# The cross-attention set-up, the tile loop and the front of the first self attention, rewritten in an eight-core transformer kernel

## The chip, the cores and the metric

The program runs on all 8 cores of one Trainium2 chip, one launch, no exchange between cores. Each core has TensorE (matmuls), VectorE, ScalarE and GpSimd beside it, and SyncE, which issues transfers. The time is that of the slowest core in microseconds (us). Each core writes 512 of the 4096 output tokens, but it works through all four batches (4096 tokens, 32 tiles of 128) until the row maxima of the first self attention are known, since the roundings there need maxima over the whole tensor.

## The reference

Four layers, with D = 320 features and a context of 4 batches of 64 tokens of 192 features. The first two matter here:

```python
# layer 0: 8 heads of 40; three groups of 16 context tokens, each with a softmax of its own
q = _heads(hidden_states @ w_q, n_heads)
z_anat = _attend(q, _heads(anat_tok @ w_k, n_heads), _heads(anat_tok @ w_v, n_heads), scale)
z_dis = _attend(q, _heads(dis_tok @ w_k_dis, n_heads), _heads(dis_tok @ w_v_dis, n_heads), scale)
z_delta = _attend(q, _heads(delta_tok @ w_k_dis, n_heads), _heads(delta_tok @ w_v_dis, n_heads), scale)
z = ANAT_GATE * z_anat + DIS_GATE * z_dis + DELTA_SCALE * z_delta
x = merged(z) @ w_out + b_out + residual
# layer 1: 20 heads of 16, operands rounded to 8 bits by a maximum over the whole tensor
q = fq_sym(x @ Wq); k = fq_sym(ctx @ Wk); v = fq_sym(ctx @ Wv)
w = fq_zero(softmax(q k^T * dh ** -0.5))
out = (w v) @ Wo + bo
```

Layer 1 does this first with the normalised x as its own context (the first self attention), then with the real context, then a feed-forward part. Layers 2 and 3 use the context once each.

## The kernel before

The program is a row of stages. In each, every engine has a list of instructions in the order written, and semaphores alone set the order between engines. A stage has blocks, and all engines meet at a block's end.

**Set-up of layer 0** (`layer0`, first block). The context projections of all three later layers come first (`ContextProjections`, L1743 keys and L1748 values; the values use a doubled copy of the context so that one call fills 128 rows). Then K and V of layer 0 (L245), which ScalarE copies to SBUF and GpSimd and VectorE spread over a block-diagonal form (L202); then two folds: queries' weights by keys, `wqk` (L254), and values by the out projection, `vwo` (L263). Features run in chunks of 128, 128 and 64, `CHUNKS`. The ring of PSUM banks has four; each call waits for the copy four back.

**Tile loop of layer 0** (second block). One tile of 128 tokens per step: TensorE turns the weighted exponentials of tile n-2 (L345), makes the scores of tile n (L336), three calls of 384 columns, the last one with 64 rows, and the output of tile n-3 (L353). VectorE weighs tile n-1 (ending in L404), centres tile n, adds tile n-3 to X (L410) and takes statistics of tile n-4. ScalarE makes exponentials and copies the turned ones. xT comes by two transfers a tile.

**Front of the first self attention** (`project_qkv`). Groups of two tiles: VectorE normalises, TensorE transposes (L740), ScalarE applies gain and shift, and TensorE makes five 256-column outputs of queries and keys and one 320-column output of values a tile. Rows 0 to 255 of the features are L760; the last 64 rows stand twice, at partitions 0 and 64, and two outputs' calls on them (L766) follow each other. VectorE takes absolute maxima, `qkv_steps` makes scales from them.

**Row maxima** (`row_maxima`). A first chunk of queries is rounded by VectorE, the others by GpSimd, and stored in three bf16 parts; stacks of 48 rows come back. For each of 640 (head, tile) pairs TensorE makes 128 x 1024 scores in two calls (L952), VectorE reduces them (L963), and ScalarE takes the exponentials and their sum (L969). PSUM holds four such tiles. GpSimd rounds the values at the end.

**End of the second cross attention** (`rounded_values`): probabilities of 8 tiles come back from DRAM, VectorE rounds them, TensorE transposes (L2261) and multiplies.

## Time and profile before

| | us |
|---|---|
| median of 3 runs (lowest to highest) | 2652.12 (2651.62 to 2703.8) |
| the profiled execution, its own time | 2652.16 |
| its span on the slowest core | 2650.4 |
| spans of the eight cores | 2642.1 to 2650.4 |
| granted TensorE clock, mean | 0.795 to 0.797 |
| busy: TensorE, VectorE, ScalarE, GpSimd | 2192.6, 1864.8, 1741.3, 427.4 |

The profile is one execution on the slowest core. PE is TensorE's matmuls, PEld its weight loads, DVE VectorE, ACT ScalarE, POOL GpSimd, SPq SyncE's issue of transfers. Matmul ends are modelled; starts and pitches are what to read. The clock is a share of 2.4 GHz, 0.50 is 1.2 GHz. An f32 call counts as two matmul instructions, called pieces here.

### The profile page before, as it was taken

What the parts mean: (1) busy time and instruction counts of PE and PEld (TensorE: products, weight loads), DVE (VectorE), ACT (ScalarE), POOL (GpSimd) and SP (SyncE); (2) the same over time, 40 slices, a digit from 0 to 9 for tenths busy, and PEclk for the clock granted to TensorE, in tenths of its full rate; (3) what the DMA queues carried; (4) which work ended last, traced back from release to release, by engine and by line L of the source; (5) the groups of instructions that cost most, each with busy time, mean ns of one, the idle gap of its engine ahead of it and who ended that gap; (6) DMA issues with size and microseconds to landing.
All of it is one profiled execution on the core that took longest, in us unless ns stands there. A gap on an engine that the chain in (4) does not pass through costs nothing. (4 is left out here: it accounts for less than half of the span.)

```text
span 2650.4 us, 26588 instructions; the slowest of 8 cores (2642.1 to 2650.4 us)
## 1 busy us (share of the span) xinstructions
PE 2192.6 (83%) x8620; PEld 836.0 (32%) x8620; DVE 1864.8 (70%) x2678; ACT 1741.3 (66%) x2689; POOL 427.4 (16%) x421
## 2 busy tenths in 40 slices
PE   6999895799999999995889999988543898797696
PEld 3455673111111111111123434344302346322444
DVE  0288332899999999996779989997597212682514
ACT  1122442899999999997999999998194213264302
POOL 1012001401211125000001010100294002222001
PEclk9999997555555555557999999999756898798898
DMA  5011200321111121021221122321015100512100
GB/s 157 13 38 30 100 1 16 64 48 38 20 46 40 28 52 37 15 36 31 42 33 34 33 53 38 61 37 29 3 77 152 32 0 14 112 31 76 40 0 11
DMA packets 62721, 113.91 MB, mean 43 GB/s; under 512 B 11323, under 2 KB 47227, under 8 KB 57563
## 3 DMA queue, kind: packets, MB, share of 16 engines
q1 hardware_dynamic: 62455, 112.08, 18.6%
q8 instruction: 69, 1.13, 0.2%
q14 instruction: 69, 0.57, 0.1%
q10 hardware_dynamic: 128, 0.13, 0.0%
HBM read 78.14 MB, written 26.12 MB: 39 GB/s over the span
## 5 line engine op out<-in xcount | busy, mean ns | idle before, releaser
L952 PE MATMUL s1m_ps_rows<-s1m_mks,s1m_mqs 48*128 48x512 bf16 x1280 | 658.8, 617 | 105.7 <-DMA s1m_mks<-ints 41.6
L963 DVE TENSOR_REDUCE s1r_ntops<-s1m_ps_rows 128x1 f32<-128x1024 f32 x640 | 724.1, 1210 | 24.6 <-PE s1m_ps_rows L952 24.6
L969 ACT ACTIVATE s1m_ps_rows<-s1m_ps_rows,s1r_ntops 128x1024 f32<-128x1024 f32 x640 | 696.4, 1088 | 30.1 <-DVE s1r_ntops L963 30.1
L1313 ACT ACTIVATE s1a_w<-s1a_ps_keys 128x1024 f32<-128x1024 f32 x640 | 593.5, 1124 | 19.6 <-PE s1a_ps_keys L1224 14.9
L1328 DVE TENSOR_SCALAR s1a_wq<-s1a_w 128x1024 bf16<-128x1024 f32 x640 | 436.4, 706 | 72.9 <-ACT s1a_w L1313 70.6
L1224 PE MATMUL s1a_ps_keys<-s_arena 128*128 128x512 bf16 x1280 | 375.1, 385 | 32.8 <-ACT s1a_w L1313 22.9
L952 PEld LDWEIGHTS s1m_ps_rows<-s1m_mks,s1m_mqs 48*128 48x128 bf16 x1280 | 82.4, 107 | 681.7 <-ACT s1m_ps_rows L969 617.7
L1238 PE MATMUL s1a_ps_z<-s1a_wq,s1a_vs 128*32 128x512 bf16 x1280 | 128.1, 391 | 33.7 <-DVE s1a_zs L1334 19.5
L1224 PEld LDWEIGHTS s1a_ps_keys<-s_arena 128*128 128x128 bf16 x1280 | 91.1, 98 | 192.9 <-ACT s1a_w L1313 117.7
L969 ACT ACTIVATION_READ_ACCUMULATOR s1m_ps_rows<-s1m_ps_rows,s1r_ntops 128x1 f32 x640 | 123.3, 193 | 0.0
L2634 DVE TENSOR_REDUCE s2a_halves<-s2a_ps_m 128x1 f32<-128x512 f32 x160 | 99.5, 683 | 32.2 <-PE s2a_ps_m L2496 31.6
L1666 DVE SCALAR_TENSOR_TENSOR f_inner<-f_ps_a,w_b,f_act_g 128x512 f32<-128x512 f32 x30 | 22.5, 751 | 130.1 <-ACT f_act_g L1639 130.1
L1639 ACT ACTIVATE f_act_g<-f_ps_g,w_b 128x512 f32<-128x512 f32 x30 | 20.6, 687 | 120.7 <-PE f_ps_a L1601 120.7
L2599 ACT ACTIVATE s2a_w<-s2a_ps_s 128x1024 f32<-128x1024 f32 x80 | 77.3, 1020 | 31.5 <-PE s2a_ps_s L2512 31.5
L784 ACT ACTIVATE s1q_xT<-s1q_ps_t,s1x_shift,s1x_gain 128x128 f32<-128x128 f32 x96 | 36.9, 455 | 89.1 <-PE s1q_ps_t L740 89.1
L2185 PE MATMUL k1s_ps_s<-s_arena,k1s_q_int 128*128 128x512 bf16 (+1 forms) x96 | 43.4, 544 | 61.6 <-ACT k1s_q_int L2197 61.6
L895 POOL TENSOR_SCALAR s_arena<-s_arena,s_inv 128x1024 f32<-128x1024 f32 x19 | 21.2, 1117 | 428.8 <-DMA ints<-s1m_stage 418.8
L1238 PEld LDWEIGHTS s1a_ps_z<-s1a_wq,s1a_vs 128*32 128x32 bf16 x1280 | 33.2, 92 | 172.8 <-issue 81.2
L364 ACT ACTIVATE s_arena<-s_arena 128x384 f32<-128x384 f32 x32 | 16.8, 524 | 100.7 <-DVE s_arena L392 100.7
L760 PE MATMUL s1q_ps<-s1q_xT,s1x_wqk 128*128 128x256 f32 x320 | 79.9, 398 | 3.0 <-ACT s1q_xT L784 1.7
L336 PE MATMUL l_ring<-s_arena 128*128 128x384 f32 (+1 forms) x192 | 77.5, 526 | 3.9 <-DMA s_arena<-in_xT_dram 3.9
L1159 POOL COPY s1a_vs<-s_arena 128x512 bf16<-128x512 bf16 x20 | 16.9, 844 | 379.4 <-PE s1a_ps_z L1238 376.3
(313 smaller groups left out, 3003.8 us busy)
## 6 DMA issues: line engine op xcount, KB each, us to landing
s_arena<-ints SPq DMA_DIRECT2D x40, 384.0 KB, 13.5
ints<-s1m_stage SPq DMA_DIRECT2D x12, 768.0 KB, 8.0
s1m_mqs<-ints SPq DMA_DIRECT2D x20, 384.0 KB, 5.4
s1m_mks<-ints SPq DMA_DIRECT2D x20, 384.0 KB, 6.9
s1x_X<-in_x_dram SPq DMA_DIRECT2D x4, 1280.0 KB, 15.9
x<-s1x_X SPq DMA_DIRECT2D x4, 1280.0 KB, 10.2
s_arena<-s1a_zs SPq DMA_DIRECT2D x80, 64.0 KB, 5.4
exps<-k1s_e SPq DMA_DIRECT2D x8, 640.0 KB, 3.0
```

Source lines behind the costliest of these rows:

```text
L336: last = nc.tensor.matmul(ps_s[:, j, 0:W], xT[j][0:kc, c, :], wqk[0:kc, c, ds(n // TB, 1), :], start=c == 0, stop=c == 2)
L760: nc.tensor.matmul(out, left(slice(0, P), c), right(slice(0, P), c), start=c == 0, stop=False)
L952: last = nc.tensor.matmul(ps[:, m % 4, c * 512:(c + 1) * 512], qs[n % 2][:, h, t * P:(t + 1) * P], ks[n % 2][:, h, c * 512:(c + 1) * 512], ...
L963: dve.tensor_reduce(ntops[:, m:m + 1], ps[:, m % 4, :], AX_X, ALU.max, negate=True).then_inc(topped, 1)
L969: act.activation(ps[:, m % 4, :], ps[:, m % 4, :], ACT.Exp, bias=ntops[:, m:m + 1], accum_out=sums[:, m:m + 1]).then_inc(exped, 1)
L1224: last = nc.tensor.matmul(ps_s[:, m % SB, a * 512:(a + 1) * 512], ks[n % 2][:, h, kt * P:(kt + 1) * P], qs[n % 2][:, h, qh * 512:(qh + 1) ...
L1238: last = nc.tensor.matmul(ps_z[32 * h:32 * h + 32, :], vs[:, n % 2, h, kt, :], wq[:, (2 * step + h // 2) % 6, (h % 2) * 512:(h % 2 + 1) * ...
L1313: act.activation(w[:, n % 4, :], ps_s[:, n % SB, :], ACT.Exp).then_inc(exped, 1)
L1328: dve.tensor_scalar(wq[:, n % 6, :], w[:, n % 4, :], MAGIC, MAGIC, ALU.add, ALU.subtract).then_inc(rounded, 1)
L2185: last = nc.tensor.matmul(ps_s[:, n % 2, c * 512:c * 512 + nh * CK], q_int[0:kc, n % 2, c, :], kblk[0:kc, c, n // TB, 0:nh, :].rearrange(" ...
L2599: act.activation(w[:, 2 * (kt % 2) + p, :], ps_s[:, p, :], ACT.Exp, scale=float(DH) ** -0.5).then_inc(exped, 1)
L2634: dve.tensor_reduce(halves[:, g % 2].rearrange("p n a -> p (n a)")[:, m:m + 1], bank["half", n], AX_X, ALU.max).then_inc(h_topped, 1)
```

## The change

It has six parts, and all other stages stay as they are.

1. Layer 0's set-up works in four chunks of 80 features (two heads each). Operands with fewer rows than 128 have the rest filled with zeros by GpSimd. VectorE spreads K and V straight from PSUM. A fold of `wqk` is one call for all batches; a fold of `vwo` is four calls onto 32 output rows each. ctxT and the V weights are issued on ScalarE's queue, and the prologue no longer waits for ctxT.
2. Set-up and tile loop are one block. Scores are made for two tiles at a time into a ring of four banks: four calls on whole rows, then two calls on the last 64 rows, at partitions 0 and 64.
3. Only layer 1's context projections stay in the set-up. Values are made by calls of 64 output rows, without the doubled copy. Those of layers 2 and 3 (`LaterContext`) move into the stage of `rounded_values`, ahead of its first transpose.
4. `project_qk`: groups of four tiles, outputs of 512 columns, and no values. The turned x is kept where the values were.
5. The values are made in `row_maxima`: 12 tiles before the first row, then one after every 16 rows. VectorE takes their maxima, three ahead of the rows, five after row 448.
6. The stacks of `row_maxima` have 128 rows, of which 80 are zeros, set by four memsets on VectorE.

```diff
+            for v in range(2):
+                pe.wait_ge(kv_filled, 5)
+                pe.wait_ge(kv_loaded if v == 0 else c_loaded, 64)
+                if v == 0:
+                    pe.wait_ge(context.tokens_loaded, 32)
+                for ch in range(C0):
+                    if n >= 4:
+                        pe.wait_ge(k_blocked, n - 3)
+                    for i in range(2):
+                        for c in range(2):
+                            tokens = nc.ctxT[:, c, :].rearrange("p (b a k) -> p a b k", b=B, k=KG0)[:, token_blocks[i]]
+                            last = nc.tensor.matmul(group_cols(bank_of(n)[0:R0, 0:G0 * B * KG0], i),
+                                                    wkv[2 * v + i][:, c, ch * R0:(ch + 1) * R0], tokens, start=c == 0, stop=c == 1)
                     last.then_inc(projected, 1)
                     n += 1
...
+            for m in range(3):
+                for ch in range(C0):
+                    pe.wait_ge(copied, n - KV - 3)
+                    nc.tensor.matmul(bank_of(n)[:, 0:W], wqT[:, ch, m * P:(m + 1) * P], kblk[:, ch].rearrange("p a k -> p (a k)"),
+                                     start=True, stop=True).then_inc(projected, 1)
+                    n += 1
+            pe.wait_ge(v_blocked, C0)
+                for g in range(G0):
+                    pe.wait_ge(copied, n - KV - 3)
+                    for ch in range(C0):
+                        last = nc.tensor.matmul(ring[ch * HW:(ch + 1) * HW, n % 4, 0:D], vblk[:, ch, g * B + b, :], wo[:, ch, :],
+                                                start=True, stop=True)
...
+            def scores(n, k, j):
+                if j:
+                    return
+                p = k % 2
+                pe.wait_ge(xT_loaded[p], 48 * (k // 2 + 1))
+                if n >= 4:
+                    pe.wait_ge(centred, n - 2 + 2)
+                for i in range(2):
+                    for c in range(2):
+                        nc.tensor.matmul(ps_s[:, (n + i) % 4, 0:W], xT[:, p, c, i * P:(i + 1) * P], wqk[:, c, n // TB, :],
+                                         start=c == 0, stop=False)
+                for i in range(2):
+                    half = slice(64 * i, 64 * i + 64)
+                    nc.tensor.matmul(ps_s[:, (n + i) % 4, 0:W], x3[half, p, :], wqk[half, 2, n // TB, :], start=False,
+                                     stop=True).then_inc(scored, 1)
...
+            def whole_rows(o):
+                s, k = divmod(o, QKC)
+                if k == 0:
+                    pe.wait_ge(made, G * (s + 1))
+                if o >= RING:
+                    pe.wait_ge(copied, o - RING + 1)
+                for c in range(2):
+                    nc.tensor.matmul(ps[:, o % RING, :], wqk[:, c, k * P:(k + 1) * P], main_rows(turned_x, G * s, G, c),
+                                     start=c == 0, stop=False)
+            def rest_rows(o, half):
+                s, k = divmod(o, QKC)
+                r = slice(64 * half, 64 * half + 64)
+                nc.tensor.matmul(ps[:, o % RING, :], wqk[r, 2, k * P:(k + 1) * P], x3[r, s % 2, :], start=False,
+                                 stop=True).then_inc(projected, 1)
...
+            for j in range(OUTS // 2):
+                for i in range(2):
+                    whole_rows(2 * j + i)
+                    n = turns(j, i)
+                    if n is not None:
+                        turn(n)
+                for i in range(2):
+                    rest_rows(2 * j + i, i)
...
+VALUES_AHEAD, VALUES_EVERY = 12, 16
+def row_jobs():
+    first = [("value", n) for n in range(VALUES_AHEAD)]
+    for m in range(BH * TB):
+        first.append(("row", m))
+        n, left = divmod(m, VALUES_EVERY)
+        if left == VALUES_EVERY - 1 and VALUES_AHEAD + n < NT:
+            first.append(("value", VALUES_AHEAD + n))
+    return first
...
-    qs = [st.sb(f"mqs{j}", [rows, GH, S], BF16) for j in range(2)]
-    ks = [st.sb(f"mks{j}", [rows, GH, S], BF16) for j in range(2)]
+    qs = [st.sb(f"mqs{j}", [P, GH, S], BF16) for j in range(2)]
+    ks = [st.sb(f"mks{j}", [P, GH, S], BF16) for j in range(2)]
...
+            def values(n, q):
+                bank = ps[:, q % RING, 0:D]
+                for c in range(2):
+                    nc.tensor.matmul(bank, vall[:, n, c * P:(c + 1) * P], wv.tile[:, c, :], start=c == 0, stop=False)
+                for half in range(2):
+                    r = slice(64 * half, 64 * half + 64)
+                    last = nc.tensor.matmul(ps[r, q % RING, 0:D], vall[r, n, 2 * P:D], wv.tile[r, 2, :], start=False, stop=True)
...
+                for stack in (qs[j], ks[j]):
+                    dve.memset(stack[:].rearrange("p a s -> p (a s)").bitcast(F32), 0.0).then_inc(padded, 1)
...
+            def value_tops(i):
+                dve.wait_ge(v_copied, VT * (i + 1))
+                dve.tensor_reduce(v_tops[:, i:i + 1], vall[:, VT * i:VT * i + VT, :].rearrange("p t n -> p (t n)"), AX_X,
+                                  ALU.max, apply_absolute_value=True).then_inc(v_topped, 1)
...
+                if m == T * (NG - 6):
+                    for i in range(ahead_tops, NT // VT):
+                        value_tops(i)
+                    dve.wait_ge(v_topped, NT // VT)
+                    dve.tensor_reduce(v_most[:], v_tops[:], AX_X, ALU.max).then_inc(v_step, 1)
...
+            for q, (what, n) in enumerate(work):
+                if what == "value":
+                    act.wait_ge(v_made, n + 1)
+                    act.activation(vall[:, n, :], ps[:, q % RING, 0:D], ACT.Copy).then_inc(v_copied, 1)
+                else:
+                    act.wait_ge(topped, n + 1)
+                    act.activation(ps[:, q % RING, :], ps[:, q % RING, :], ACT.Exp, bias=ntops[:, n:n + 1],
+                                   accum_out=sums[:, n:n + 1]).then_inc(exped, 1)
...
+def context_values(nc, bank, w, b):
+    for a in range(2):
+        for c in range(2):
+            last = nc.tensor.matmul(bank[a * CK:(a + 1) * CK], nc.ctxT[:, c, b * CK:(b + 1) * CK], w[:, c, :],
+                                    start=c == 0, stop=c == 1)
...
+    def products(self, pe):
+        pe.wait_ge(self.loaded, self.total)
+        pe.wait_ge(self.filled, 4)
+        for i in range(2):
+            bank = self.ps[:, i, :]
+            for m in range(3):
+                context_keys(self.nc, bank[:, m * CK:(m + 1) * CK], self.w[i][0], m, CK)
+            context_values(self.nc, bank[:, 3 * CK:3 * CK + D], self.w[i][1], 0).then_inc(self.made, 1)
...
             pe.sem_inc(turned, 2)
+            later.products(pe)
```

TensorE's list at the fold of `wqk` in the set-up, before: each output waits for a free bank and takes a 384-column call and two shorter ones on the other heads, three times over for the row chunks.

```order
L254 MATMUL l_ring<-s_arena 128x384 [waits l0_copied]
L254 MATMUL l_ring<-s_arena 128x3x64
L254 MATMUL l_ring<-s_arena 128x3x32
L254 MATMUL l_ring<-s_arena 64x384 [waits l0_copied]
L254 MATMUL l_ring<-s_arena 64x3x64
L254 MATMUL l_ring<-s_arena 64x3x32
L263 MATMUL l_ring<-s_arena 128x320 [waits l0_copied,l0_v_blocked]
L263 MATMUL l_ring<-s_arena 128x320 x2
```

The same place after the change, TensorE from the last context values to the first output of `vwo`:

```order
L1819 MATMUL l_ring<-s_arena,ctxT 64x320 x3
L294 MATMUL l_ring<-s_arena 128x384 [waits l0_copied,l0_k_blocked,l0_w_loaded]
L294 MATMUL l_ring<-s_arena 128x384 [waits l0_copied] x11
L302 MATMUL l_ring<-s_arena 32x320 [waits l0_copied,l0_v_blocked]
L302 MATMUL l_ring<-s_arena 32x320 x3
```

36 calls became 12, and the 36 calls of the second fold became 48 of 32 rows. Right behind the last of them the scores follow (L319), which wait for the copies and for xT, with no end of a block between.

TensorE's list in the tile loop, before, one tile:

```order
L345 MATMUL l_ps_t<-ident,s_arena 128x128 [waits l0_turn_copied,l0_weighted]
L345 MATMUL l_ps_t<-ident,s_arena 128x128 x2
L336 MATMUL l_ring<-s_arena 128x384 [waits l0_centred,l0_xT_loaded1]
L336 MATMUL l_ring<-s_arena 128x384 x2
L353 MATMUL l_ps_o<-s_arena 128x320 [waits l0_added,l0_turn_copied]
L353 MATMUL l_ps_o<-s_arena 128x320 x2
```

And after, two tiles:

```order
L331 MATMUL l_ps_t<-ident,s_arena 128x128 [waits l0_turn_copied,l0_weighted]
L331 MATMUL l_ps_t<-ident,s_arena 128x128 x2
L319 MATMUL l_ring<-s_arena 128x384 [waits l0_centred,l0_xT_loaded0]
L319 MATMUL l_ring<-s_arena 128x384 x3
L323 MATMUL l_ring<-s_arena 128x384 x2
L339 MATMUL l_ps_o<-s_arena 128x320 [waits l0_added,l0_turn_copied]
L339 MATMUL l_ps_o<-s_arena 128x320 x2
```

The six score calls of two tiles stand between one turn and one out; the next turn and out follow with no scores between.

TensorE's list among the row maxima, after (L1010 and L1013 are a value tile, L1022 a row):

```order
L1022 MATMUL s1m_ps_rows<-s1m_mks,s1m_mqs 128x512 [waits s1m_m_exped]
L1022 MATMUL s1m_ps_rows<-s1m_mks,s1m_mqs 128x512
L1010 MATMUL s1m_ps_rows<-s1m_wv,s_arena 128x320 [waits s1m_m_exped]
L1010 MATMUL s1m_ps_rows<-s1m_wv,s_arena 128x320
L1013 MATMUL s1m_ps_rows<-s1m_wv,s_arena 64x320 x2
```

A value tile takes a place in the ring of four like a row; before, the rows alone stood there.

## Rows read from the trace of the kernel before

**Rows 1.** Stretches: busy us (x instructions) of PE, PEld, DVE, ACT, POOL, clock, DMA, GB/s.

```profile
0.00:119.30 119.30, 92.39 (x252) 48.78 (x252) 13.33 (x27) 19.79 (x52) 15.46 (x27) 0.99 0.33 89
119.30:264.50 145.20, 141.09 (x480) 77.80 (x480) 115.27 (x288) 32.21 (x64) 27.61 (x32) 0.97 0.13 35
...
269.00:437.00 168.00, 160.19 (x768) 118.75 (x768) 56.72 (x96) 69.54 (x208) 0.00 (x0) 0.97 0.12 40
437.00:474.70 37.70, 0.00 (x0) 0.00 (x0) 7.55 (x22) 1.28 (x1) 19.64 (x15) 0.50 0.28 70
474.70:1198.00 723.30, 658.84 (x1280) 82.40 (x1280) 722.22 (x639) 720.96 (x1275) 131.29 (x105) 0.50 0.18 37
...
2009.80:2060.00 50.20, 23.92 (x208) 15.78 (x208) 30.78 (x47) 14.66 (x24) 11.26 (x11) 0.77 0.73 218
```

**Rows 2.** Timeline, set-up: start us, us, engine, line, op, out<-in, count [idle before].

```profile
11.84 0.59 SPq L118 DMA_DIRECT2D s_arena<-in_L_w_k_dram  x1
...
15.78 6.76 PE L1743 MATMUL l_ring<-ctxT,s_arena 128*128 128x256 f32 x12 [15.78 <-DMA s_arena<-in_L_Wv_dram]
...
22.46 10.98 PE L1748 MATMUL l_ring<-s_arena 128*128 128x320 f32 x16
...
25.30 0.44 ACT L1761 ACTIVATE s_arena<-l_ring 128x320 f32<-128x320 f32 x1 [2.35 <-PE l_ring L1748]
...
45.37 14.87 PE L245 MATMUL l_ring<-ctxT,s_arena 128*128 128x64 f32 x48
...
67.56 23.85 PE L254 MATMUL l_ring<-s_arena 128*128 128x384 f32 x72 [7.33 <-DVE s_arena L202]
...
91.34 24.15 PE L263 MATMUL l_ring<-s_arena 128*128 128x320 f32 x72
...
119.35 8.66 PE L336 MATMUL l_ring<-s_arena 128*128 128x384 f32 x12 [3.85 <-DMA s_arena<-in_xT_dram]
```

**Rows 3.** Timeline of one tile of the tile loop.

```profile
208.22 0.52 PEld L345 LDWEIGHTS l_ps_t<-ident,s_arena 128*128 128x128 f32 x3
...
208.68 0.49 DVE L410 TENSOR_TENSOR s_arena<-l_ps_o,s1x_X 128x320 f32<-128x320 f32 x1 [0.52 <-PE l_ps_o L353]
...
208.81 2.29 PE L336 MATMUL l_ring<-s_arena 128*128 128x384 f32 x6
...
210.82 0.56 DVE L404 TENSOR_TENSOR s_arena<-s_arena,l_gated 128x384 f32<-128x384 f32 x1
...
211.03 1.88 PE L353 MATMUL l_ps_o<-s_arena 128*128 128x320 f32 x6
...
212.49 0.52 PEld L345 LDWEIGHTS l_ps_t<-ident,s_arena 128*128 128x128 f32 x3
```

**Rows 4.** Timeline of one group of two tiles, front of the self attention.

```profile
285.35 3.32 PEld L760 LDWEIGHTS s1q_ps<-s1q_xT,s1x_wqk 128*128 128x128 f32 x16 [0.59 <-ACT s1q_xT L784]
...
288.70 0.47 PEld L740 LDWEIGHTS s1q_ps_t<-ident,s1q_xn 128*128 128x128 f32 x3
...
289.33 0.73 PEld L766 LDWEIGHTS s1q_ps<-s1q_xT,s1x_wqk 64*128 64x128 f32 x8 [0.17 <-issue]
...
290.39 0.73 PEld L760 LDWEIGHTS s1q_ps<-s1q_xT,s1x_wqk 128*128 128x128 f32 x4 [0.33 <-issue]
...
295.25 3.32 PEld L760 LDWEIGHTS s1q_ps<-s1q_xT,s1x_wqk 128*128 128x128 f32 x16 [0.59 <-ACT s1q_xT L784]
```

**Rows 5.** Timeline: eight row maxima on VectorE; ahead, one reduction over 1280 elements.

```profile
68.50 1.47 DVE L1776 TENSOR_REDUCE ctx_tops<-s_arena 128x1 f32<-128x1280 f32 x1
...
559.50 9.13 DVE L963 TENSOR_REDUCE s1r_ntops<-s1m_ps_rows 128x1 f32<-128x1024 f32 x8
```

**Rows 6.** Timeline: eight f32 pieces on four column strips; then a window late in the program.

```profile
2341.25 1.06 PE L2523 MATMUL s2a_ps_z<-s2a_w,s2a_vs 128*32 128x512 f32 x8
...
2461.00:2464.00 3.00, 1.35 (x3) 0.68 (x4) 1.65 (x2) 1.46 (x2) 0.00 (x0) 1.00 0.00 0
```

**Rows 7.** Timeline: TensorE's first transpose of the rounded second cross attention's end.

```profile
2028.41 2.31 PE L2261 MATMUL k1a_ps_p<-identb,k1a_wq 128*128 128x128 bf16 x20 [31.78 <-DMA k1a_bo<-in_L_bo_dram]
```

More of the change, by code:

```diff
@@ L379, in _ @@
             dve.wait_ge(gates_set, 3)
-            dve.wait_ge(x_loaded, 64)
+            dve.wait_ge(blk_filled, 2)
+            for n in range(KV):
+                dve.wait_ge(projected, n + 1)
+                spread_heads(dve, (kblk, vblk)[n // C0], bank_of(n), n % C0).then_inc((k_blocked, v_blocked)[n // C0], 1)
+            dve.wait_ge(copied, NJ)
+            context.round_first(dve)
+            dve.sem_inc(centred, 2)
+            dve.sem_inc(added, 2)
             def spread(t):
@@ L729, in _ @@
                     largest(s - 2)
-            largest(QKV_GROUPS - 1)
+            largest(QK_GROUPS - 1)
+        @block.gpsimd
+        def _(pool):
+            for n in range(NT):
+                s, i = divmod(n, G)
+                pool.wait_ge(made, n + 1)
+                for half in range(2):
+                    rows, cols = slice(64 * half, 64 * half + 64), slice(i * P + 64 * half, i * P + 64 * half + 64)
+                    last = pool.tensor_copy(turned_x[rows, n, 2 * P:D], x3[rows, s % 2, cols])
+                last.then_inc(kept, 1)
         @block.tensor
@@ L815, in qkv_steps, with _ @@
     with nc.Block() as block:
+        @block.sync
+        def _(sp):
+            load_rows_twice(sp, wv.tile, wv.dram, wv.loaded)
         @block.vector
@@ L837, in _, with __init__ @@
         def _(pool):
-            pool.wait_ge(step, 6)
-            pool.partition_all_reduce(all_three[:], three[:], P, RMAX).then_inc(whole, 1)
+            pool.wait_ge(step, 5)
+            pool.partition_all_reduce(all_two[:], two[:], P, RMAX).then_inc(whole, 1)
+class ValueWeights:
+    total = 48
+    def __init__(self, st, dram):
+        self.tile, self.dram, self.loaded = st.sb("wv", [P, 3, D]), dram, st.sem("wv_loaded")
 def load_stack(sp, stack, first, parts, g, loaded):
@@ L1724, in load @@
+        self.loaded, self.tokens_loaded, self.filled, self.step, self.whole = (st.sem("ctx_" + s) for s in (
+            "loaded", "tokens_loaded", "filled", "step", "whole"))
     def load(self, sp):
-        for tiles, drams in zip(self.w, self.names):
-            for tile, dram in zip(tiles, drams):
-                load_rows(sp, tile, dram, self.loaded, D, CCHUNKS)
-    def double(self, pool):
-        for c, (_, rows) in enumerate(CCHUNKS):
-            src = self.nc.ctxT[0:rows, c, :].rearrange("p (b k) -> p b k", b=B).unsqueeze(2)
-            pool.tensor_copy(self.twice[0:rows, c], src.broadcast_to([rows, B, 2, CK])).then_inc(self.doubled, 1)
-        pool.memset(self.vblk[:], 0.0).then_inc(self.doubled, 1)
@@ L1752, in copies @@
[L1752 to L1762 removed]
+        for tile, dram in zip(self.w, self.drams):
+            load_rows(sp, tile, dram, self.loaded, D, CCHUNKS)
@@ L2100, in finish, with ahead @@
             e = RowsBack(st, Ed)
-            probability_step(nc, st, sums[:], small, nc.context.dkv[:, 1:2], e.load_first)
-            rounded_values(nc, A, st, sums, self.zscale, e, following)
+            later = LaterContext(nc, st, A)
+            def ahead(sp):
+                e.load_first(sp)
+                later.load(sp)
+            probability_step(nc, st, sums[:], small, nc.context.dkv[:, 1:2], ahead)
+            rounded_values(nc, A, st, sums, self.zscale, e, following, later)
 class RowsBack:
@@ L2271, in _ @@
             act.sem_inc(copied, 2)
+            later.copies(act)
             def copy(n, k, j):
@@ L2282, in _ @@
         def _(pool):
+            later.fill(pool)
             tail.pad(pool)
```

550 lines of the change are left out of this document (270 added, 280 removed).

## The prediction

> **What bounds the kernel now.** I read the stretches first [rows 1], then the order of time inside each [rows 2 to 5]. Each of the five stretches that the change touches ends on another engine. In the first cross attention's set-up (0 to 119.3 us) TensorE is the only engine with much to do, 92.4 us. In its tile loop (119.3 to 264.5) TensorE is busy 141.1 of 145.2 us and VectorE 115.3. In the front of the self attention (269 to 437) TensorE is busy 160.2 of 168. Then come 37.7 us in which TensorE does nothing. In the row maxima (474.7 to 1198) VectorE and ScalarE are both full, 722.2 and 721.0 of 723.3 us, and TensorE runs at a granted clock of 0.50 although it is busy 658.8 us. So work taken from TensorE pays before 437 us, is free between 437 and 474.7, and work added after that costs what it takes of VectorE and ScalarE.
>
> The clock column reads 0.99 over the set-up [rows 1], but the matmuls say otherwise: 16 pieces of 320 columns take 10.98 us, 0.69 each, at 22 us, and 72 such pieces 24.15 us, 0.335 each, after 91 us [rows 2]. So TensorE runs at 1.2 GHz first and at 2.4 later, and the clock is a term of its own. (Each f32 call is two pieces in these counts.)
>
> **Set-up of the first cross attention.** Before: first scores at 119.35 us [rows 2]. After, TensorE's list is: 32 narrow K and V calls (64 pieces), 6 context key calls, 16 context value calls 64 wide, 12 wqk folds and 48 vwo folds 32 wide (96 pieces), and then the scores, with no end of a block and no cold load between.
> - Start: 15.78 us before, behind 12 weight loads. Eight of these now come later or from ScalarE's queue, 0.55 us of issue each as an estimate from the one shown (0.59) and its shorter twin [rows 2], and the prologue's wait for ctxT (1.6 us) goes: 15.8 - 4.4 - 1.6 = 9.8 us.
> - Narrow calls: 48 pieces took 14.87 us, 0.31 each; 64 give 19.8 at most. Their weights are 80 wide and not 128, so I take 17.6; at 2.4 GHz 10. VectorE's eight spreads of 384 elements (0.56 us, as the centring there) hide behind them, since the ring has four banks.
> - Context keys: as before, 6.8 us (12 pieces, 6.76).
> - Context values: 32 pieces. One after the other they cost 22 us at 1.2 GHz (0.69) and 10.7 at 2.4 (0.335). Eight pieces on four column strips took 1.06 us [rows 6], 0.13 each, which is 4.2 us. Two strips lie between: 7.6.
> - wqk folds: 24 pieces in place of 72 that took 23.85 us. Six such pieces take 2.22 us at 2.4 GHz (208.81 to 211.03 in [rows 3]): 24 x 0.37 = 8.9; at 1.2 GHz 24 x 0.72 = 17 (12 took 8.66 [rows 2]).
> - vwo folds: 96 pieces on four strips in place of 72 that took 24.15. At 0.13 less the narrower 320 columns 8 us; ScalarE's 12 copies of 0.44 plus hand-over, some 7, hide under them. Without overlap 32.
>
> Sum 9.8 + 17.6 + 6.8 + 7.6 + 8.9 + 8 = 58.7; scores start near 60, **59 us earlier**. Bounds: all at 1.2 GHz with little overlap 91 (28 gained), all fast 43 (76 gained). VectorE's rounding of the context is queued ahead of the first centring, but ends before it: its wait for the all-reduce now starts at 42 us. X needs to be there only for the first add.
>
> **The tile loop.** A tile now costs TensorE a turn 0.59 (208.22 to 208.81), scores 2.22 and out 1.46 (211.03 to 212.49): 4.27 us [rows 3]. A pair's scores become four whole-row calls and two 64-row calls at once, five calls' time for six: 5 x 0.74 = 3.7 us for 4.44. TensorE alone would then need 3.9 a tile. But the pair is one block in TensorE's order, ahead of out(n-3). From a turn to the end of that out is 0.59 + 3.7 + 1.46 = 5.75; VectorE's add starts 0.46 later (208.22 to 208.68) and its weigh, behind add and stat, ends 2.70 after that (210.82 + 0.56 - 208.68), and the turn two tiles on waits for that weigh. 5.75 + 3.16 = 8.9 a pair, 4.46 a tile: the chain costs more than the engine gains. 31 x 0.19 = +6 us, less 4 for the first scores, which find a fast clock (12 pieces in 8.66 before): **+2 us**, from -16 (no chain, 3.9 a tile) to +8.
>
> At both ends of the 64-row calls the weight loads stand idle for 0.17 and 0.33 us, marked "issue" [rows 4]. The Trainium skill, "TensorEngine Tiling (Array Packing)", Key Properties, has it that changing the tiling mode drains TensorE; by that each pair still pays its switches, and 3.7 would be nearer 4, +0.15 us a tile.
>
> **Front of the self attention.** Two tiles take 9.90 us (285.35 to 295.25), 16 times: 158.4. After: 20 pairs of outputs, each 8 pieces of 512 columns and one concurrent pair of halves. 16 pieces of 256 columns take 3.35 us, so 8 of 512 take 3.35; the halves take 1.06 (289.33 to 290.39) for the same columns; a turn 0.63 [rows 4]. 20 x 4.41 + 32 x 0.63 = 108.4, plus 2.5 for two more turns before the first product: 110.9, **47 us less**. ScalarE (69.5 us busy before) and VectorE (56.7) stay below that [rows 1]. Halves that don't overlap would take 17 of it back.
>
> **Twelve value tiles ahead.** TensorE is idle in that gap, 29 us of it in the block where they stand. One is three call times: 2.0 us fast (3 x 0.67), 4.1 slow (3 x 1.38). The engine has been idle and starts slow: two slow and ten fast, 28 us. **Nothing**, while the cover holds; all slow they end 20 us late. The four memsets on VectorE fall in its idle time before the first load.
>
> **Twenty value tiles among the rows.** VectorE's pitch is 9.13 / 8 = 1.14 us [rows 5]. Each value takes ScalarE a copy of 0.44: 8.8 us. With fast pieces the slot's value (2.0), next row (0.5) and reduce (1.14) take 3.7 with hand-overs, against three rows in flight, 3.4: 0.3 x 20 = 6. VectorE's five late reductions over 1280 elements cost 1.47 each [rows 5], 7.4, less one row of slack: 6. **+21 us.** GpSimd's value rounding moves from 991 to about 1075 us, and still ends before the rows do.
>
> **Later context.** Its 12 narrow and 8 wide calls now stand ahead of TensorE's first transpose, which starts at 2028.41 [rows 7], and need 9 (fast) to 18 us (slow) from about 2024 on. Behind them wait the transposes, ScalarE's copies and so VectorE's third tile. The stretch is full of transfers (share 0.73 [rows 1]), which go on meanwhile: **+6 us**, 0 to +13.
>
> **Sum.** 2650.4 - 59 + 2 - 47 + 21 + 6 = 2573.4 us of span. The profiled execution took 2652.16, 1.8 more than its span, and the median of the runs is 2652.12, the same: **2575 us**, 2.9% faster.
>
> **Rivals.**
> 1. TensorE stays at 1.2 GHz among the rows. For it: 720 us at 0.50 with 48-row operands, busy 91%. Against: the operands become 128 rows, and at 2461 to 2464 us the clock was 1.00 with TensorE busy 1.35 of 3 us [rows 6]. A value then holds its slot for 4.1 + 1.0 + 1.14 - 3.4 = 2.8 us beyond its cover, 56 in place of 15: +41, 2616 us; with late values ahead up to 2636. Half the time slow: 2595. The Trainium skill, "TensorE: Matmul & The Clock Gate", Part 1, ties the clock to how busy the engine is and its LDWEIGHTS step says that row count doesn't matter for time; by that the padding would change nothing, and this case would hold. The trace disagrees so far as TensorE busy 91% was given 0.50. Chance 0.22, and 0.12 for the half.
> 2. The set-up stays slow, as its first 45 us of matmuls did: 31 us fewer, 2606. Chance 0.10.
> 3. The chain in the tile loop doesn't bind: 18 us more, 2557. Chance 0.12.
> 4. Slower than before: a row of maxima gets dearer because 128-row pieces hold TensorE above the pitch. TensorE needs some 1.0 of 1.14 us now; were a piece over 0.57 us, every row would grow. At 1.26 us a row, 640 x 0.12 = 77 eats the whole gain; above that it is slower, 2660 at 1.27. Against it: the 16 pieces that took 10.98 us have 128 and 64 rows by turns and one pitch [rows 2]. Chance 0.02.
>
> The forecast case (2560 to 2595) keeps 0.42. The range is 2548 to 2622: it takes in rival 3, rival 2 and the middle of rival 1. Two per cent, about what a measurement here tells from no change, is 2599 us. Below it lie the forecast, rival 3, most of the half-slow case and parts of the others: 0.70; within 0.28; slower 0.02.
>
> **What would show it.** First scores near 60 us; a pair of tiles every 8.9 us; the front in 115 to 122 us; rows starting 35 to 39 us after the front ends; a granted clock near 1.00 among the rows and 20 gaps of ScalarE well under 1 us; TensorE's first transpose of the later stage some 5 to 8 us late. It is wrong if the clock among the rows stays 0.50, or if 80-wide and 32-wide pieces don't run as priced.

## The result

The changed kernel takes 2559.98 us (median of 4 executions, 2554.11 to 2609.93; the profiled one 2554.49, span 2552.4 us), the kernel before 2651.87 in the same session. The ratio is 0.966, with a 95% interval of 0.961 to 0.971. Measured once more beside the last experiments it was 2554.77 us, ratio 0.9625 (0.9612 to 0.9638). In some executions of most kernels here one half of the chip runs a few per cent longer; the ratios leave those out (the others are called undisturbed below), the medians don't. Forecast were 2575 us and a range of 2548 to 2622.

Where the spans part, by the same event in both traces (core 6 before, core 0 after; those are the slowest cores):

| event | before | after | gained in the part | forecast |
|---|---|---|---|---|
| first scores of the tile loop | 119.35 | 41.94 | 77.4 | 59 |
| first transpose of the front | 269.98 | 193.97 | -1.4 | -2 |
| front's last absolute maxima end | 435.92 | 308.44 | 51.5 | 47 |
| first row of maxima on TensorE | 474.71 | 347.70 | -0.5 | 0 |
| last exponentials of the rows end | 1201.10 | 1098.13 | -24.0 | -21 |
| exponentials' load, second cross attention's end | 2009.81 | 1908.38 | -1.5 | 0 |
| first product of the feed-forward | 2069.74 | 1973.96 | -5.6 | -6 |
| end of the span | 2650.4 | 2552.4 | 2.2 | 0 |

The stages from the end of the rows to that load, and those behind the feed-forward's first product, hold nothing of the change; the 1.5 and 2.2 us are less than cores of one execution differ there (from the end of the rows to the end of the span, the eight cores take 1445.9 to 1454.7 us after, 1444.0 to 1450.7 before).

### The profile page after: what moved, and what is told of

It is laid out like the page before. It is cut to its first block and busy times, and to the rows that moved or that the text cites. A ratio compares the mean times of both kernels' runs of the same rounds, so it can differ in the third digit from the quotient of the medians.

```text
span 2552.4 us, 26233 instructions; the slowest of 8 cores (2541.1 to 2552.4 us)
## 1 busy us (share of the span) xinstructions
PE 1874.2 (73%) x8460; PEld 759.3 (30%) x8460; DVE 1868.3 (73%) x2667; ACT 1737.3 (68%) x2635; POOL 440.4 (17%) x490
## 5 line engine op out<-in xcount | busy, mean ns | idle before, releaser
L1022 PE MATMUL s1m_ps_rows<-s1m_mks,s1m_mqs 128*128 128x512 bf16 x1280 | 396.2, 398 | 299.4 <-ACT s1m_ps_rows L1075 293.4
L1022 PEld LDWEIGHTS s1m_ps_rows<-s1m_mks,s1m_mqs 128*128 128x128 bf16 x1280 | 77.4, 98 | 619.7 <-ACT s1m_ps_rows L1075 598.9
L782 PE MATMUL s1q_ps<-s_arena,s1x_wqk 128*128 128x512 f32 x160 | 78.1, 618 | 1.2 <-ACT s1q_x L815 1.2
L2328 POOL TENSOR_TENSOR k1s_e<-k1s_e,k1s_top 128x1280 f32<-128x1280 f32 x32 | 74.8, 2341 | 3.0 <-DVE k1s_top L2306 3.0
L1708 PE MATMUL f_ps_g<-f_hT,w_w 128*128 128x512 f32 x120 | 66.3, 635 | 2.5 <-ACT f_hT L1740 2.5
```

What stands on the lines that cost most here:

```text
L782: nc.tensor.matmul(ps[:, o % RING, :], wqk[:, c, k * P:(k + 1) * P], main_rows(turned_x, G * s, G, c), start=c == 0, stop=False)
L1022: last = nc.tensor.matmul(ps[:, q % RING, c * 512:(c + 1) * 512], qs[n % 2][:, h, t * P:(t + 1) * P], ks[n % 2][:, h, c * 512:(c + 1) * 51 ...
L1708: nc.tensor.matmul(ps[:, f % 2, :], w1[:, m, first + f * P:first + (f + 1) * P], hT[:, j, m, :], start=m == 0, stop=False)
L2328: pool.tensor_tensor(s, s, top[:, n % EB, :].unsqueeze(2).broadcast_to([P, H, CK]), ALU.subtract).then_inc(centred, 1)
```

## The profile after

The stretches first. As in [rows 1]: busy us (x instructions) of PE, PEld, DVE, ACT, POOL, clock, DMA share, GB/s; set-up, tile loop, front, rows with values, rows behind them.

```profile
0.00:41.90 41.90, 29.63 (x228) 20.03 (x228) 10.88 (x26) 15.32 (x32) 10.27 (x27) 1.00 0.89 217
41.90:187.00 145.10, 125.62 (x480) 72.76 (x480) 114.35 (x286) 30.55 (x64) 27.39 (x32) 0.99 0.14 36
199.40:310.00 110.60, 105.06 (x324) 45.01 (x324) 38.97 (x60) 51.97 (x124) 13.64 (x58) 0.98 0.12 43
347.70:730.00 382.30, 242.22 (x809) 59.88 (x810) 366.37 (x323) 371.59 (x663) 63.17 (x47) 0.95 0.17 38
730.00:1095.00 365.00, 197.48 (x632) 36.05 (x632) 364.93 (x325) 357.74 (x633) 68.92 (x59) 0.97 0.17 33
```

The set-up has a third of its length. In the tile loop TensorE is busy 125.6 us and not 141.1, and the stretch is as long as before. Among the rows the clock reads 0.95 and 0.97 where [rows 1] has 0.50, and TensorE is busy for some 60% of the time.

The set-up on TensorE: start us, us, engine, line, op, out<-in, count [idle before].

```profile
11.51 8.00 PE L276 MATMUL l_ring<-ctxT,s_arena 128*80 128x64 f32 x64 [11.51 <-DMA s_arena<-in_L_w_k_dis_dram]
19.34 2.90 PE L1811 MATMUL l_ring<-ctxT,s_arena 128*128 128x256 f32 x12
22.08 4.53 PE L1819 MATMUL l_ring<-s_arena,ctxT 128*64 128x320 f32 x32
26.54 8.01 PE L294 MATMUL l_ring<-s_arena 128*128 128x384 f32 x24
34.47 6.67 PE L302 MATMUL l_ring<-s_arena 128*32 128x320 f32 x96
41.94 2.82 PE L319 MATMUL l_ring<-s_arena 128*128 128x384 f32 x8 [0.80 <-ACT s_arena L364]
```

64 narrow pieces take 7.8 us; in [rows 2] 48 took 14.87. Pieces of 320 columns on two strips pitch at 0.14 us, on four at 0.07. The same 384-column pieces that took 0.72 each at the tile loop's start before take 0.33 here. The first 24 narrow pieces take 4.2 us, the other 40 3.6: eight of them take some 1.4 us up to 15.7 us and 0.72 from there on. So TensorE runs at 2.4 GHz from 15.7 us on in this core, and from 13.5 to 17.7 us on in the eight cores, while the kernel before ran at 1.2 GHz until 72 to 80 us.

A pair of tiles in the tile loop, from turn to turn but one (L331 turn, L319 and L323 scores, L339 out, L423 add, L415 weigh):

```profile
101.19 0.55 PE L331 MATMUL l_ps_t<-ident,s_arena 128*128 128x128 f32 x3 [0.84 <-DVE s_arena L415]
...
101.57 2.75 PE L319 MATMUL l_ring<-s_arena 128*128 128x384 f32 x8
...
104.25 0.92 PE L323 MATMUL l_ring<-s_arena 64*128 64x384 f32 x4
...
105.09 1.88 PE L339 MATMUL l_ps_o<-s_arena 128*128 128x320 f32 x6
...
107.01 0.49 DVE L423 TENSOR_TENSOR s_arena<-l_ps_o,s1x_X 128x320 f32<-128x320 f32 x1 [0.67 <-PE l_ps_o L339]
...
109.14 0.56 DVE L415 TENSOR_TENSOR s_arena<-s_arena,l_gated 128x384 f32<-128x384 f32 x1
...
109.76 0.55 PE L331 MATMUL l_ps_t<-ident,s_arena 128*128 128x128 f32 x3 [0.84 <-DVE s_arena L415]
```

The pair takes 8.57 us. The last turn had to wait 0.84 us for the weigh that ended just ahead of it. That weigh is the last of VectorE's work that starts, without a gap, with the add at 107.01; the add waited for the out at 105.09, which stood behind the pair's scores.

One pair of outputs of the front, with two turns in it:

```profile
243.53 1.98 PE L782 MATMUL s1q_ps<-s_arena,s1x_wqk 128*128 128x512 f32 x4
245.35 0.49 PE L771 MATMUL s1q_ps_t<-ident,s1q_xn 128*128 128x128 f32 x3
...
247.81 1.13 PE L788 MATMUL s1q_ps<-s1q_x,s1x_wqk 64*128 64x512 f32 x4
248.87 3.70 PE L782 MATMUL s1q_ps<-s_arena,s1x_wqk 128*128 128x512 f32 x8
```

5.34 us with two turns (243.53 to 248.87), 4.69 without; five pairs and eight turns take 26.08 (222.79 to 248.87), which is the front's work on eight tiles, or 6.52 us for two. The stretch of [rows 4] took 9.90 for two.

VectorE among the rows: a run of 16 rows behind a value, then one behind a slower value; and the late reductions of the values.

```profile
404.82 18.19 DVE L1054 TENSOR_REDUCE s1r_ntops<-s1m_ps_rows 128x1 f32<-128x1024 f32 x16 [0.51 <-PE s1m_ps_rows L1022]
...
630.75 18.19 DVE L1054 TENSOR_REDUCE s1r_ntops<-s1m_ps_rows 128x1 f32<-128x1024 f32 x16 [2.11 <-PE s1m_ps_rows L1022]
...
873.34 7.05 DVE L1048 TENSOR_REDUCE s1m_v_tops<-s_arena 128x1 f32<-128x1280 f32 x5
```

Sixteen rows take 18.19 us, the pitch of [rows 5]. The value tile behind them leaves VectorE idle for 0.51 us, 17 times; three times, at 631, 651 and 671 us, for 2.1. At the first of these the value's four whole-row pieces take 2.37 us and not 1.34, and the clock of 628 to 632 us reads 0.74. The clock also falls where no value stands, and nothing waits: from 391 to 398 us it reads 0.50. Five late reductions take 7.05 us. With the copies inside those gaps, 17 x 0.51 + 3 x 2.1 + 7.05 = 22.0 of the 24.0 us.

TensorE at the end of the second cross attention, where [rows 7] had its first transpose:

```profile
1924.27 2.59 PE L1811 MATMUL k1a_ps_ctx<-ctxT,k1a_ctx_w 128*128 128x64 f32 x12 [29.36 <-DMA k1a_ctx_w<-in_L_Wv_dram]
...
1933.69 1.42 PE L2417 MATMUL k1a_ps_p<-identb,k1a_wq 128*128 128x128 bf16 x20
```

## Experiments

The edits are shown abridged.

**Rows of the operands among the row maxima.** The change's stacks, but only 48 of their rows read:

```diff
-  matmul(ps[...], qs[n % 2][:, h, ...], ks[n % 2][:, h, ...])
+  matmul(ps[...], qs[n % 2][0:48, h, ...], ks[n % 2][0:48, h, ...])
```

> The changed kernel, but the matmuls of the row maxima read 48 of the 128 rows of their stacks; the other 80 rows are zeros, so the result stays the same. Theory A: the rows that an operand fills decide the granted clock. Then it falls from 0.95 to 0.97 among the rows back to about 0.50, and a value tile holds VectorE up by 2.1 us or more (as the three late ones do in the trace of the changed kernel) and not by 0.51: 20 x 1.6 to 20 x 2.3, so 32 to 46 us more, 2592 to 2606 us. Theory B: the f32 value tiles among the rows keep the clock up. Then the clock stays near 0.97 and the time near 2560 us.

2585.58 and 2588.22 us in the undisturbed executions, ratio to the kernel before 0.975 (0.972 to 0.978): 31 to 33 us more than the changed kernel. First the stretch 347.7 to 730, then VectorE at its end:

```profile
347.70:730.00 382.30, 329.80 (x744) 68.22 (x744) 339.89 (x299) 346.08 (x613) 65.59 (x48) 0.58 0.17 37
...
719.04 18.19 DVE L1054 TENSOR_REDUCE s1r_ntops<-s1m_ps_rows 128x1 f32<-128x1024 f32 x16 [2.29 <-PE s1m_ps_rows L1022]
```

The stretch reads 0.58, the one behind it 0.51. Each value now costs some 2.3 us (2.29 for most, the first up to 2.5): 20 x 2.29 against 17 x 0.51 + 3 x 2.1 is 31 us, the whole difference. TensorE is busy for 86% of this stretch, and for 63% in the changed kernel's. Theory A holds; the value tiles don't keep the clock up.

**The padding alone.** The kernel before, with:

```diff
-    qs = [st.sb(f"mqs{j}", [rows, GH, S], BF16) for j in range(2)]   # ks too
+    qs = [st.sb(f"mqs{j}", [P, GH, S], BF16) for j in range(2)]
+                sp.wait_ge(padded, 2 * (n + 1))  # ahead of a stack's first load
+            for j in range(2):                  # VectorE, behind its first chunk
+                for stack in (qs[j], ks[j]): dve.memset(stack, 0.0)
```

> The kernel before with one thing of the change alone: the stacks of the row maxima have 128 rows, 80 of them zeros set by four memsets on VectorE ahead of the rows. Theory A (rows decide the clock): the clock among the rows rises from 0.50 to above 0.9 and TensorE's busy time there falls from 659 to some 390 us, but VectorE and ScalarE keep the pitch of 1.13 us, so the time stays within 5 us of before: the padding pays only where something else runs among the rows. Theory B (a faster TensorE shortens a row too): some 0.01 us or more a row, 6 us or more faster. If the clock stays at 0.50, the change's clock came from the value tiles.

Ratio to the kernel before 0.9995 (0.9965 to 1.0025). Its stretch, to be held against the fifth row of [rows 1]:

```profile
474.70:1198.00 723.30, 388.85 (x1249) 72.91 (x1272) 722.12 (x639) 723.30 (x1280) 129.45 (x103) 0.98 0.18 36
```

TensorE's busy time falls from 658.84 to 388.85 us, the clock rises from 0.50 to 0.98, and nothing is gained. The padding is worth 31 us in the changed kernel and none in this one.

**Rows of the operands in the set-up.**

```diff
-  tokens = nc.ctxT[:, c, :] ...          wkv[2 * v + i][:, c, ...]
+  tokens = nc.ctxT[0:kc, c, :] ...       wkv[2 * v + i][0:kc, c, ...]   # kc = 128, 64
-  wqT[:, ch, ...], kblk[:, ch]           vblk[:, ch, ...], wo[:, ch, :]
+  wqT[0:80, ch, ...], kblk[0:80, ch]     vblk[0:80, ch, ...], wo[0:80, ch, :]
   # context keys and values, here and in the later stage: 0:kc likewise
```

> The changed kernel, but in the set-up of the first cross attention every matmul reads only the rows that hold data: 64 in the second chunk of the context, 80 in the folds; the rest is zeros, so the result stays the same (the two later context projections read 64 rows too). Theory A: rows decide the clock here as well. Then the K and V pieces take 0.25 us and not 0.125, the whole set-up some 30 us more, first scores at 65 to 75 us, and the time is 2580 to 2592 us. Theory B: order, width and strips of the calls made the set-up fast: first scores stay at 42 us, time 2560 us.

2608.36 to 2609.58 us in the undisturbed executions, ratio 0.983 (0.981 to 0.986): 54 us more, of which I had expected some 30. TensorE's set-up, and the stretch of the context values:

```profile
12.05 17.64 PE L277 MATMUL l_ring<-ctxT,s_arena 128*80 128x64 f32 x64 [12.05 <-DMA s_arena<-in_L_w_k_dis_dram]
29.62 6.76 PE L1812 MATMUL l_ring<-ctxT,s_arena 128*128 128x256 f32 x12
36.31 20.18 PE L1820 MATMUL l_ring<-s_arena,ctxT 128*64 128x320 f32 x32
56.41 15.73 PE L295 MATMUL l_ring<-s_arena 80*128 80x384 f32 x24
72.07 13.03 PE L303 MATMUL l_ring<-s_arena 80*32 80x320 f32 x96
85.90 5.46 PE L320 MATMUL l_ring<-s_arena 128*128 128x384 f32 x8 [0.80 <-ACT s_arena L365]
...
36.30:56.40 20.10, 20.10 (x33) 4.58 (x32) 0.00 (x0) 1.69 (x4) 0.00 (x0) 1.00 0.30 86
```

K and V, context keys and folds take twice as long, as theory A has it, 28 us together (17.6, 6.7, 15.7 and 13.0 for 7.8, 2.7, 7.9 and 6.7; the first scores then run at 1.2 GHz too). The missing part is the context values: 20.1 us for 4.5. Calls of 128 and of 64 rows follow each other there, a piece every 0.63 us, the 0.69 of a piece alone in [rows 2] and not half of it: the two column strips no longer run side by side. The Trainium skill, "TensorEngine Tiling (Array Packing)", Key Properties, has it that a change of the tiling mode drains TensorE; this row fits that. The same calls in the end of the second cross attention take 16.6 us for 9.4.

The folds say something more. Their 80-row pieces follow each other for 29 us at 1.2 GHz, and TensorE doesn't come up. It does behind the first scores, whose whole-row calls start at 85.90: between 88 and 92 us in the eight cores.

The clock column reads 1.00 in this slow stretch, much as it read 0.99 in the set-up of the kernel before. There the durations of equal pieces have to be read, not the column.

**Rows of the folds alone.** Of the diff above only its last two lines, - and +.

> The changed kernel with 80 rows in place of 128 in the operands of the two folds alone; K, V and context calls stay padded. Theory A (the clock falls with the rows filled, within a stretch of 15 us): the folds take 16 and 13 us as in the kernel with all set-up operands unpadded, 14 us more, some 2569 us. Theory B (80-row calls run as fast as 128-row ones once the clock is up; only the start of the set-up needed full rows): folds stay at 8.0 and 6.7 us, time 2554 to 2560 us.

One undisturbed execution, 2556.36 us. Its folds (core 4):

```profile
25.30 8.01 PE L294 MATMUL l_ring<-s_arena 80*128 80x384 f32 x24
33.24 6.67 PE L302 MATMUL l_ring<-s_arena 80*32 80x320 f32 x96
```

8.0 and 6.7 us as with 128 rows. Theory B holds: once the clock is up, fewer rows don't lengthen a piece, and the clock doesn't fall during the folds. What the padding gives in the set-up is the early rise, within the first narrow calls.

**One tile's scores at a time.**

```diff
-  if j: return                                       # scores of both tiles at j == 0
-  for i in range(2): whole rows of tile n + i; then 64 rows of n and n + 1
+  whole rows of tile n; then 64 rows of tile n       # at every step
```

> The changed kernel with the scores of one tile at a time, as before: four calls' time, no two 64-row calls side by side. Theory A: a pair now takes 8.58 us because of a chain from turn through the pair's scores and out, and VectorE's add and weigh, back to the turn; single tiles need TensorE's own 4.27 us each, so 8.54 a pair: the tile loop stays at 145 us and the time within 3 us of the changed kernel. Theory B: the pairing pays what it saves on TensorE, 0.37 us a tile: 12 us more without it, 2572 us.

2550.32 to 2569.91 us, median 2554.78, ratio 0.964 (0.959 to 0.969): no difference. TensorE (core 4):

```profile
99.09 0.49 PE L327 MATMUL l_ps_t<-ident,s_arena 128*128 128x128 f32 x3
...
103.36 0.49 PE L327 MATMUL l_ps_t<-ident,s_arena 128*128 128x128 f32 x3
```

4.27 us a tile, TensorE's own time, without a gap. In the changed kernel TensorE has some 0.5 us less to do a tile (see the split block below) and waits that long for the chain. Theory A holds: the pairing bought nothing.

**The output ahead of the scores.**

```diff
-  pipeline(NT, [(turn, 2), (scores, 0), (out, 3)])
+  pipeline(NT, [(turn, 2), (out, 3), (scores, 0)])
-  pipeline(NT, [(weigh, 1), (centre, 0), (add, 3), (stat, 4)])
+  pipeline(NT, [(weigh, 1), (add, 3), (centre, 0), (stat, 4)])
```

> The changed kernel with the output of tile n-3 ahead of the pair of scores in TensorE's list, and VectorE's add ahead of its centring, so that the chain no longer holds the pair's scores. Theory A (the chain binds): a pair falls from 8.58 us towards TensorE's own 7.8, or VectorE's own work of some 7.3 with its waits; tile loop 125 to 137 us and not 146, time 2540 to 2551 us. Theory B (another chain, over centring and exponentials, is as long): a pair stays at 8.5 or longer, time 2558 to 2565 us.

2560.99 and 2563.97 us in the undisturbed executions, too few for an interval: not faster. The pair (core 4):

```profile
100.31 0.55 PE L331 MATMUL l_ps_t<-ident,s_arena 128*128 128x128 f32 x3
...
103.91 0.55 PE L331 MATMUL l_ps_t<-ident,s_arena 128*128 128x128 f32 x3 [1.43 <-DVE s_arena L415]
...
105.91 2.74 PE L319 MATMUL l_ring<-s_arena 128*128 128x384 f32 x8
108.58 0.92 PE L323 MATMUL l_ring<-s_arena 64*128 64x384 f32 x4
109.43 0.55 PE L331 MATMUL l_ps_t<-ident,s_arena 128*128 128x128 f32 x3
```

9.12 us a pair (100.31 to 109.43). The next centring waits 1.5 us for the 64-row scores, which now come last; the turn behind it waits 1.43 for the weigh, which is behind the centring. Theory B holds. By both runs the block of six score calls looks like the trouble, wherever it stands; the next run tests that.

**The block split.** So this version shares it out: the whole-row calls of the first tile and both 64-row calls in one step, the whole-row calls of the second tile in the other.

```diff
 def scores(n, k, j):
+    if j == 0: wait for xT and centred, as before
+    for c in range(2): whole rows of tile n   # j == 1: closes the sum
+    if j == 0:
+        for i in range(2): 64 rows of tile n + i   # i == 1: opens the sum
```

> The changed kernel with the pair's six score calls shared out: in the first step of a pair the two whole-row calls of its first tile and both 64-row calls (the second one opens its sum), in the second step the two whole-row calls of the second tile. Theory A (the chain from turn over the pair's scores and out to the next turn but one binds): the first step's scores are 1.3 us shorter, so a pair falls from 8.58 us to TensorE's own 7.8: 0.6 to 0.8 us less for 16 pairs, 10 to 12 us, 2542 to 2546 us by the trace. Theory B (some chain over centring and exponentials takes over, as when the output went first and a pair took 9.12): a pair stays above 8.4 and the time within 3 us.

2533.3 to 2538.07 us in the undisturbed executions, ratio to the kernel before 0.9557 (0.9542 to 0.9571), where the changed kernel beside it, the run below, has 0.9625 (0.9612 to 0.9638): 17 us faster. A pair (core 0):

```profile
101.59 0.49 PE L334 MATMUL l_ps_t<-ident,s_arena 128*128 128x128 f32 x3
101.92 1.46 PE L317 MATMUL l_ring<-s_arena 128*128 128x384 f32 x4
103.30 0.92 PE L324 MATMUL l_ring<-s_arena 64*128 64x384 f32 x4
...
105.87 0.49 PE L334 MATMUL l_ps_t<-ident,s_arena 128*128 128x128 f32 x3
106.20 1.46 PE L317 MATMUL l_ring<-s_arena 128*128 128x384 f32 x4
...
109.10 0.49 PE L334 MATMUL l_ps_t<-ident,s_arena 128*128 128x128 f32 x3
```

7.51 us a pair (101.59 to 109.10), TensorE full: 16 x 1.06 is the 17 us, more than the 12 expected, since TensorE's own time for a pair is 7.5 and not 7.8. The chain was the bound, and the size of the block was what made it long.

> The changed kernel itself once more, as the measure for the two kernels beside it: 2554 to 2566 us.

2554.77 us, as told above.

**All values ahead, and none.** Two kernels:

```diff
-VALUES_AHEAD, VALUES_EVERY = 12, 16
+VALUES_AHEAD, VALUES_EVERY = 32, 16    # all ahead
+VALUES_AHEAD, VALUES_EVERY = 0, 12     # none ahead
```

> The changed kernel with all 32 value tiles ahead of the rows. Theory A (the cover of the gap is used up: TensorE ends its 12 tiles 3.0 us before the first row, one takes 1.96): rows start 20 x 1.96 - 3 = 36 us later, the rows themselves lose the 24 us that values and late reductions cost: 12 us more, 2567 to 2572 us. Theory B (the first row waits for transfers that would come later anyway, or the rows don't get the 24 us back): 2560 or over 2580 us.

2576.49 us in the profiled execution, 2595.54 in the other undisturbed one; the interval of the ratio, 0.951 to 0.990, tells little, so the traces must. The rows start 37 us later (first reduction 385.78 for 348.74), run without a gap, and the stage behind them starts at 1113.62 for 1100.33: 13 us later, as theory A has it. Cores 0 to 3 bear it out: their spans have a median of 2561.7 us for 2549.0 in the changed kernel. The rest of the 22 us stands in cores 4 to 7 alone (2569.9 for 2546.9), in stages that the edit doesn't touch.

> The changed kernel with no value tile ahead of the rows and one after every 12 rows, until row 384. Theory A: the rows start when they do now (39 us after the front's last reduction), and 12 more values among them cost 12 x 0.51 and three more late reductions 4.3 us, 10 us more, 2566 to 2571 us. Theory B: the twelve values ahead bring TensorE to the fast clock, and without them the rows begin at 1.2 GHz; then the first values cost 2.3 us each as with 48 rows, up to 25 us more if that lasts for all of them.

2581.96 to 2585.2 us, 28 more than the changed kernel, where theory A had 10. The rows start when they did (348.90). Two of the runs of twelve rows (core 5):

```profile
522.51 13.67 DVE L1054 TENSOR_REDUCE s1r_ntops<-s1m_ps_rows 128x1 f32<-128x1024 f32 x12 [0.51 <-PE s1m_ps_rows L1022]
538.50 13.67 DVE L1054 TENSOR_REDUCE s1r_ntops<-s1m_ps_rows 128x1 f32<-128x1024 f32 x12 [2.32 <-PE s1m_ps_rows L1022]
```

About every third value costs 2.3 us and the others 0.51, all along the rows, and in six of the eight cores the first four values are fast: theory B's reason doesn't hold either. Nine of the 32 are slow, 9 x 1.8 = 16 us above theory A's count. By their price, which is that of the values at 1.2 GHz, TensorE falls to that clock again and again. In the changed kernel that happened to two or three values in each of the eight cores, anywhere between 369 and 726 us.

**Later context spread over the tiles.**

```diff
-  later.products(pe)
-  pipeline(TB, [(turn, 1), (pv, 2), (wo, 3)])
+  pipeline(TB, [(turn, 1), (later.piece(pe), 1), (pv, 2), (wo, 3)])   # 8 pieces
```

TensorE's wait for the out weights moves from the head of the list to the first output.

> The changed kernel, but the eight pieces of the later context projections stand one behind each tile's transpose in the end of the second cross attention, and TensorE's wait for the out projection's weights stands ahead of the first output and not ahead of everything. Theory A (the 9.4 us of products and that wait are the path): the first transpose starts some 9 us earlier, at 1924 to 1926 by the changed kernel's clock, and of this 4 to 6 us stay at the end, since each tile now costs TensorE up to 0.9 us more than VectorE's 3.3: 2549 to 2552 us by the trace. Theory B (VectorE's and the transfers' pace sets the end anyway): no gain, within 2 us.

2551.39 to 2556.22 us, median 2554.58: no difference, theory B. GpSimd, VectorE and TensorE (core 0):

```profile
1924.87 1.25 PE L2427 MATMUL k1a_ps_p<-identb,k1a_wq 128*128 128x128 bf16 x10 [29.45 <-DVE k1a_wq L2414]
...
1938.99 10.26 POOL L2052 TENSOR_TENSOR own_x<-own_x,k1a_bo 128x320 f32<-128x320 f32 x8 [13.62 <-issue]
1939.94 0.49 DVE L2032 TENSOR_TENSOR own_x<-k1a_ps_o,own_x 128x320 f32<-128x320 f32 x1 [8.34 <-POOL own_x L2052]
...
1940.57 3.54 PE L2008 MATMUL k1a_ps_o<-k1a_wo,k1a_zT 128*128 128x320 f32 x6 [4.35 <-DVE own_x L2032]
```

The first transpose starts 9 us earlier (1924.87 for 1933.69), the last output ends 3 us later (1964.4 for 1961.5). VectorE's first add waits 8.34 us for GpSimd's bias, and TensorE's second output 4.35 for that add. The bias itself starts 5 us later than in the changed kernel (1938.99 for 1933.90), where the first add didn't wait for it. It waits for transfers; why they came later is open.

**Split block and spread context together.** Both of these diffs.

> Both: the pair's scores shared out over its two steps, and the later context projections spread over the tiles of the second cross attention's end. The two places lie apart and add: 14 to 18 us less than the changed kernel if both hold, 2537 to 2542 us by the trace; 4 to 6 less if only the second does.

2528.7 to 2537.75 us, median of the undisturbed executions 2532.4, ratio to the kernel before 0.9544 (0.9531 to 0.9557). It beats the kernel before by 120 us and the changed kernel by 22 us. Against the split block alone the intervals overlap, so nothing is shown for the spread context beside it.

## Why the prediction held, and where it missed

The time lies in the range, 15 to 20 us under the forecast. It lies on rival 3's 2557 us, and rival 3 is false: the gain came from elsewhere, and the time alone would have misled. Step by step:

- **Set-up, forecast 59 us, measured 77.4.** This is the term that failed in size. The step was "64 give 19.8 at most ... I take 17.6; at 2.4 GHz 10", and likewise 6.8 for the context keys: both took the slow clock of the kernel before as given, until 34 us. They took 7.8 and 2.7, and rival 2 (the set-up stays slow) is out. The start was 1.7 us later than forecast, the strips better (4.5 for 7.6). The bound "all fast 43" was the case, and 41.9 came out. What made it so is the padding to 128 rows, by the experiment that took it away: 44 us of set-up, 28 of them in calls that only ran at half the clock, 16 in context values whose strips no longer overlapped. I weighed it among the rows, where 48 rows stood beside 0.50, and not here, where 128 and 64 rows by turns stood beside 1.2 GHz in [rows 2].
- **Tile loop, forecast +2, measured +1.4 with the preparation behind it.** The sum came out by luck: both of its terms failed, and they cancelled. The chain was right in its links, but the scores took 3.5 us and not 3.7 (nor nearly 4, as the sentence on the drain had it), so a pair takes 8.57 us for a forecast 8.9. That is 0.03 above two tiles before, half a us in all where 6 were forecast. The 4 us for the first scores never came:

```profile
49.13 0.55 PE L331 MATMUL l_ps_t<-ident,s_arena 128*128 128x128 f32 x3 [3.52 <-DVE s_arena L415]
49.52 4.44 PE L319 MATMUL l_ring<-s_arena 128*128 128x384 f32 x8
```

  The first scores found the fast clock, but then TensorE waited 3.52 us for the first weigh, and the next pair's whole-row calls took 4.44 us for 2.75, at a clock of 0.59 (50 to 54 us). The third turn starts 16.4 us behind the first scores, and 16.5 before. Rival 3 (the chain doesn't bind) is out, and by the split block its 18 us were there to be had.
- **Front, forecast 47, measured 51.5.** A pair took 4.69 for 4.41, a turn 0.33 for 0.63: 20 x 0.28 more and 32 x 0.30 less.
- **Twelve values ahead, forecast 0, measured 0.5.** They ended 3.0 us ahead of the first row.
- **Twenty values among the rows, forecast 21, measured 24.0.** 0.51 a value and not 0.74, reductions 7.05, and three slow values, which the forecast didn't have. Rival 4 (a dearer row) is out: sixteen rows take 18.19 us, the pitch of before. GpSimd's rounding of the values, forecast near 1075 us, came at 953 and delayed nothing.
- **Later context, forecast 6, measured 5.6.** First transpose 6.7 us late.
- **Rival 1, the clock among the rows, at 0.34 the largest.** It didn't come, for the reason given against it. Taken by itself it was worth 31 us, for a forecast 41. The Trainium skill, "TensorE: Matmul & The Clock Gate", Part 1, ties the clock to how busy the engine is. The traces disagree among the rows: with 48 rows TensorE was busy 91% [rows 1] and had 0.50, with 128 rows busy 54% and had 0.98. The Trainium skill, "TensorE: Matmul & The Clock Gate", section "Why this matters for your kernels", has it that a single matmul on 32 rows takes the time of one on 128. The folds of 80 rows agree, at one clock (8.0 and 6.7 us either way); a row piece doesn't where the clock goes with the rows (0.62 us on average with 48 rows, 0.39 with 128).

## What to carry to other kernels

When a stretch shows a granted clock of 0.50 with TensorE busy, look at how many rows the operands fill, and pad with zeros where something waits for TensorE; where nothing does, as in the row maxima of the kernel before, it gives nothing. When calls are fused to save engine time, follow the chain through the fused block: a larger block between a turn and its output gave back all that it saved, and the same calls shared out over two steps gave 17 us. And hold each term against its own row: here a sum was right with both terms wrong.
